# Shared expert placed behind the router, second barrier placed ahead of the row fetches, two rewritten order strings

**Profile.** How to read it: one execution, slowest core, us unless ns; L and a number is a source line. 1 busy time by engine, 2 the same in 40 slices (tenths; PEclk the granted TensorE clock), 3 DMA queues, 4 the chain that set the end, 5 groups by cost and what they waited for, 6 DMA issues and landing times.

```text
span 1919.6 us, 34344 instructions
## 1 busy us (share of the span) xinstructions
PE 1531.2 (80%) x13736; PEld 1129.2 (59%) x13736; DVE 1193.2 (62%) x3547; ACT 438.0 (23%) x873; POOL 200.5 (10%) x269
## 2 busy tenths in 40 slices
PE   5798788978766968977788833999747899979887
PEld 3476666766643846655555732988734456754646
DVE  4668677887855667573645651333347777768665
ACT  2221222112211123421234210222223201321101
POOL 0000000000000000010120132333351101010000
PEclk9889898998855989985899966999979999989989
DMA  8000000000000020000000008889720000000000
GB/s 329 9 1 1 1 5 1 1 1 1 9 5 1 1 105 1 2 8 1 8 2 2 4 8 300 276 274 281 233 70 22 19 5 18 23 23 1 4 0 8
DMA packets 44121, 99.03 MB, mean 52 GB/s; under 512 B 8312, under 2 KB 24240, under 8 KB 43088
## 3 DMA queue, kind: packets, MB, share of 16 engines
q1 hardware_dynamic: 35152, 68.01, 10.7%
q0 software_dynamic: 8256, 15.84, 3.0%
q10 hardware_dynamic: 576, 13.25, 1.7%
HBM read 86.78 MB, written 10.29 MB: 51 GB/s over the span
## 4 chain that ended last, share of the span: by engine, by line
PE 58%; DVE 24%; DMA 6%; issue 5%; ACT 5%; POOL 2%; PEld 1%; another core or an unknown queue 0%; POOLq 0%; SPq 0%; DVEq 0%; PEldq 0%
PE bank L651 26%; DVE nmaxw L1341 5%; PE bank L696 4%; PE bank L720 4%; PE bank L667 4%; PE bank L732 3%; PE bank L747 3%; DMA M<-xn,M 3%; ACT M L1120 3%; PE bank L882 2%; DVE M L1355 2%; PE bank L672 2%; DMA W<-in_ed 2%; DVE nt_tail L1307 1%; PE bank L728 1%
## 5 line engine op out<-in xcount | busy, mean ns | idle before, releaser
L651 PEld LDWEIGHTS bank<-xnT_all,W 128*128 128x128 f32 (+1 forms) x2624 | 326.4, 199 | 32.4 <-issue 12.6
L651 PE MATMUL bank<-xnT_all,W 128*128 128x112 f32 (+1 forms) x2624 | 333.1, 284 | 8.1 <-issue 3.2
L1341 DVE TENSOR_REDUCE nmaxw<-bank 112x4 f32<-112x1500 f32 x96 | 165.3, 1722 | 132.9 <-PE bank L696 132.3
L1120 ACT ACTIVATE M<-bank 125x1344 f32<-125x1344 f32 x96 | 124.0, 1291 | 260.5 <-PE bank L720 260.5
L651 PE MATMUL bank<-W,M 128*112 128x256 f32 (+2 forms) x544 | 149.9, 400 | 27.8 <-DVE M L1366 18.2
L651 PE MATMUL bank<-W,xnT_all 128*112 128x512 f32 (+4 forms) x416 | 145.9, 489 | 2.1 <-DVE sc L1658 1.2
L651 PE MATMUL bank<-M,W 128*96 128x128 f32 x1024 | 127.0, 278 | 5.1 <-DMA W<-in_ed 3.7
L651 PEld LDWEIGHTS bank<-M,W 128*96 128x96 f32 x1024 | 119.2, 166 | 16.7 <-DMA W<-in_ed 7.1
L1604 DVE COPY M<-bank 128x256 f32<-128x256 f32 x64 | 27.2, 425 | 160.6 <-PE bank L958 160.6
L603 POOL DMA_INDIRECT token<-tok_all,scat_all x64 | 60.4, 945 | 622.4 <-DVE slot_all L1581 602.0
L651 PEld LDWEIGHTS bank<-W,M 128*112 128x112 f32 (+2 forms) x544 | 92.6, 190 | 48.0 <-issue 19.2
(11 more groups left out here) (226 smaller groups left out, 2265.0 us busy)
## 6 DMA issues: line engine op xcount, KB each, us to landing
W<-in_eg SPq DMA_DIRECT2D x64, 384.0 KB, 3.8
W<-in_ed SPq DMA_DIRECT2D x64, 192.0 KB, 5.1
y<-M SPq DMA_DIRECT2D x64, 128.0 KB
W<-in_wc SPq DMA_DIRECT2D x1, 6672.0 KB, 30.0
W<-in_wa ACTq DMA_DIRECT2D x1, 6152.0 KB, 18.1
W<-in_wa ACTq DMA_DIRECT2D x1, 4096.0 KB, 29.6
W<-in_wb SPq DMA_DIRECT2D x1, 3584.0 KB, 11.0
cx<-in_ctxT SPq DMA_DIRECT2D x16, 187.5 KB
```

The lines of the kernel that those rows point to most:

```text
L651: last = nc.tensor.matmul(out, l, r, start=n == 0, stop=n == len(pairs) - 1)
L1120: L.probs_ready.by(nc.scalar.activation(L.PT[0:KP].rearrange("p g j t -> p g (j t)"), L.four[0:KP, :, 0:KJ * TQ], ACT.Exp))
L1341: L.nmax_ready.by(v.tensor_reduce(L.nmaxw[:, c, 16:128:32], L.four[0:TQ, :, 0:TK], AX_X, ALU.max, negate=True))
```

**Timings so far.**

| | before |
|---|---|
| median of 3 runs | 1927.47 us |
| lowest and highest | 1922.42, 1927.49 us |
| the profiled execution's own time | 1921.37 us |
| its span in the trace | 1919.6 us |
| TensorE busy | 1531.2 us (80%) |
| VectorE busy | 1193.2 us (62%) |
| ScalarE busy | 438.0 us (23%) |
| GpSimd busy | 200.5 us (10%) |
| mean granted TensorE clock | 0.891 |

**Computes.**

```python
# layer 1, feed-forward: x is all 896 tokens x 256, in order
probs = softmax(x @ router_w.T)                  # 64 experts
topk_w, topk_ids = top_k(probs, 8); topk_w /= sum(topk_w)
pos = cumsum(onehot(topk_ids))[...] - 1          # place of a token in its expert's list, over all tokens
idx = where(pos < 128, expert * 128 + pos, dropped)
x_buf[idx] = x[token]                            # 64 lists of up to 128 tokens
y = (silu(x_buf @ w_gate) * (x_buf @ w_up)) @ w_down
routed = sum over the 8 of y[idx] * topk_w
gu = x @ ws_gate_up
shared = (silu(gu[:, :192]) * gu[:, 192:]) @ ws_down
x = x + routed + shared
# layer 2, attention over the context, 16 heads
x = x + softmax(q(layernorm(x)) @ k(ctx).T / 4) @ v(ctx) @ Wo
```

**Change tried.** Four things are changed. In the last stage of phase A (route1) the shared expert's steps, gate and up (gu), the gated product (glu) and down (dn), leave the main stream and open the tail stream, behind a new step "given" at which TensorE waits for the block's slots; a rule is added for dn. At the second barrier GpSimd opens the barrier and writes the ones beside the values first, and then waits for the experts' stores and issues the 16 fetches; TensorE's wait for those ones moves from the head of phase C to the step q of each lane's first block. Both order strings are rewritten from end to end (only their first lines are shown).

```diff
-    "route1": ("lg gu ra rb rc pos pa pb0 pb1 pb2 pb3 pc glu dn", "res free"),
+    "route1": ("lg ra rb rc pos pa pb0 pb1 pb2 pb3 pc given", "gu glu dn res free"),
...
-              "route1": "dn",                       # FIRST_IN_O
+              "route1": None,
...
+    if stage == "route1" and name == "dn" and n % 2 == 0 and (s, "mlp2", n + 1, "tail", "free") not in done:
+        return False
...
 ORDER_A = (
-    "30000003003330333030030303030303030303030303030300033000000100000111303000103131310304333330301431031043043103"
+    "00300000000300333330303003030303030303030303003003030000030311100113301031331310010313413040304440333040401334"
...
 ORDER_C = (
-    "00330000030003033303330330300330303003030303030303030300033000000000000030031033310301301033131330134130040403"
+    "00000000000030033300333303333030030303003000030300300033000013030010030003011301131103303330030340033444304403"
...
@@ gpsimd, behind the experts
-            for r in range(RING):
-                pool.wait_ge(y_out[r], 16 * (E1 // RING + 1))
...
-            for L in lanes:
-                fetch(L, L.s)
             release()
             restart()
             for L in lanes:
                 ones_beside_values(L)
+            for r in range(RING):
+                pool.wait_ge(y_out[r], 16 * (E1 // RING + 1))
+            for L in lanes:
+                fetch(L, L.s)
...
@@ tensor, route1
                 logits(L, b, L.A, w("r1"), E1)
+                yield "pos"
+                L.mask_ready.wait(pe)
+                L.pos_sums.by(mm(L.A[0:TQ, 0:E1], [(const("before")[0:TQ, 0:TQ], L.r[1][:]), (ones[0:TQ, :], L.r[3][:])]))
+                yield "given"
+                L.slots_ready.wait(pe)
+
+            def route1_tail(L, b, n):
                 s3, d3 = w("s1", 2), w("d1", 2)
                 yield "gu"
                 gate_up(L, b, s3[:, :, 0:F1], s3[:, :, F1:2 * F1], FH, 1)
-                yield "pos"
-                L.mask_ready.wait(pe)
-                L.pos_sums.by(mm(L.A[0:TQ, 0:E1], [(const("before")[0:TQ, 0:TQ], L.r[1][:]), (ones[0:TQ, :], L.r[3][:])]))
                 yield "dn"
                 L.h_ready.wait(pe)
                 L.out_sums.by(mm(L.O[0:TQ, 0:DM], [(L.hT[0:FH, 2 + c, :], d3[0:FH, c, :]) for c in range(2)]))
-
-            def route1_tail(L, b, n):
                 yield from res_tail(L)
-                L.slots_ready.wait(pe)
...
@@ tensor, phase C
             def xattn(L, b, n):
-                yield from cross16(L, b, n, "xattn", w("q3"), w("k3"), w("v3"), w("o3"), L.vs_sums, L.qs_sums)
+                for name in cross16(L, b, n, "xattn", w("q3"), w("k3"), w("v3"), w("o3"), L.vs_sums, L.qs_sums):
+                    yield name
+                    if name == "q" and n == 0:
+                        pe.wait_ge(vconst, 11 + L.s)
...
-            pe.wait_ge(vconst, 12)
```

More of the change, by code:

```diff
@@ L117 @@
 T_TAKEN, T_FREED = ("turn", "logits", "gt", "zT"), ("taken", "lfree", "gfree", "zfree")
-FIRST_IN_O = {"attn0": "k", "ffn0": "d0", "attn1": "v", "mlp1": "f2a", "attn2": "k", "mlp2": "f2a", "route1": "dn",
+FIRST_IN_O = {"attn0": "k", "ffn0": "d0", "attn1": "v", "mlp1": "f2a", "attn2": "k", "mlp2": "f2a", "route1": None,
               "xattn": "k", "ffn2": "p0", "attn3": "v", "ffn3": "d0"}
@@ L235 @@
-ORDER_C = (
-    "00330000030003033303330330300330303003030303030303030300033000000000000030031033310301301033131330134130040403"
[L237 to L242, removed]
+    "00300000000300333330303003030303030303030303003003030000130311100113301031310310010313413040304440333040401334"
@@ new lines @@
+    "10304030043030033000030301300000101340100111430000110430001130000011010300001300013001003110100101001131000100"
+    "01043000030431000000010100313111100131013110013131434003043301303100041001413130314034041340333403301313033030"
+    "30003403101141413130101401113113111011134043104111400000001303043403033013414001304031141000043341044030330430"
+    "10333001333100033301130031111001010310331010010341300300430444030044300300044141000300004031010403000141401010"
+    "43301001010030103040003013300444104044001313140010143030000110113010110000000311013000000003300013001010301311"
@@ new lines @@
+    "10101310340344401141414331104430444430443444400434414033033313300343310343440343130334140303311430303340013434"
+    "33331303333333340314030315331333113120130344341041523303232354314340133442034444334330334445343453514333142143"
+    "13433331333134333311343430334143133443331434333433433333313343343433434431333433430243404004114344140114304304"
+    "43520303403104343403333033104324143043403403303510334433031343031444440423004320342344401444440504004343441054"
+    "44303303154410530230344014433030304134043030303030330001010303101333310331344441313410440142130303101122123121"
@@ new lines @@
+    "30553310013300110300033503333132133333134444434413240032434045431404343433100100001000110034111312431340440040"
+    "33333404340433330400333333500043340450404404330350303032303000032031315030130303030113030530530033353530304333"
+    "03043033043030133030013301030031140113401314031013110131314133010301401330400344430440040110304334443444100431"
+    "43113313333333340000400040004044344333333333331144130111111144444444")
+ORDER_C = (
+    "00000000000030033300333303333030030303003000030300300033000013030010030003011301131103303330030340033444304403"
+    "33030344033314310130401430130010033040310031103110130130113031110313100030131031031430431030300034314410441343"
+    "34001303144304130414133014014301414330441334303310314100100301301001143310110140004000043001341000340000000430"
+    "44340430304043003400444300303403044403030333044030304003003003300300010130303404303333333331301130303130313113"
+    "13110303033031331303033033030330300343333344304334434040430403031303113031103103131103031110341310304031030401"
+    "33103400030303434431331444033413041404440343431013130431344433313334004143441413303043104311430143413014304310"
+    "044031144343344033034040031341343143410310130033003030304141")
@@ L1210, in _ @@
                 ("attn0", "main"): attn0, ("attn0", "tail"): attn0_tail, ("ffn0", "main"): ffn0, ("attn1", "main"): attn1,
-                ("mlp1", "main"): mlp1, ("attn2", "main"): attn2, ("mlp2", "main"): mlp2, ("route1", "main"): route1})
+                ("mlp1", "main"): mlp1, ("attn2", "main"): attn2, ("mlp2", "main"): mlp2, ("route1", "main"): route1,
+                ("route1", "tail"): route1_tail})
             barrier(act)
```

**Predicted.** TensorE was taken to stand still for GpSimd at both barriers and elsewhere to wait mostly for VectorE in short pieces. Gains of 9 + 9 + 2 = 20 us took 1927.5 to about 1907 us, range 1882 to 1932 us.

**Outcome.** The kernel now needs 6.9% less time.

| | before | after |
|---|---|---|
| median of 4 runs | 1924.95 us | 1793.52 us |
| lowest and highest | 1919.11, 1927.49 us | 1786.23, 1794.84 us |
| ratio, 95% interval | | 0.9313 (0.9279 to 0.9348) |
| span of the profiled execution | 1919.6 us | 1784.4 us |
| TensorE busy | 1531.2 us (80%) | 1489.7 us (83%) |

The kernel is 131 us faster, where 20 us were forecast. VectorE's work is unchanged. TensorE has the same 13,736 matmuls and is busy 41.5 us less; the rest of the difference is idle time that is gone.

A forecast was written before the change was run, and what follows sets the result against it.

The forecast's parts named there:

- Nothing in the rows prices them; I take them as 2 us of gain: Rewritten order strings over the remaining 1,600 us of phases A and C: 2 us of gain, with a wide spread.
- the new strings, laid out for a clock that TensorE isn't always granted, pair the lanes worse: Long stages: 2% of 1,600 us or 32 us lost against 18 us gained, time 1941 us; chance of slower 0.14.
- The first barrier: Ahead of the experts: spread scatters end near 1149 us, shared expert's matmuls fill part of the wait; 9 us of gain.
- The second barrier: Ahead of phase C: opening it first lets keys and values be computed sooner, inside the 27.9 us wait; 9 us of gain.
- 20 us of earlier opening: Second barrier: both lanes' keys and values computed some 20 us sooner, but counted as 9 us of gain, not 20.
- the first lane's rows about 6 us sooner: Second barrier: fetches start some 5 us later, first lane's rows arrive about 6 us sooner, the second lane's no sooner.

**Why the prediction was right about the direction and wrong about the size.**

The forecast was 1907 us (1882 to 1932), as the sum of 9 us at the first barrier, 9 us at the second and 2 us for the rewritten order strings. Measured were 1793.5 us against 1925 us before, so it was wrong by 113 us.

**The step that failed: "Nothing in the rows prices them; I take them as 2 us of gain".** The main cause of the outcome is the rewritten order of phase A. The kernel before with this order string alone took 1827.4 us against 1923.2 us: 96 us of 130. The changed kernel with the old string put back took 1929.6 us, no faster than before. The gain is made mostly far ahead of the router: the last accumulation of layer 0's feed-forward block is reached at 592.2 and not 673.8 us, with as many matmuls behind it (4,780 and 4,778), and TensorE there is idle 42.1 us less and busy 39.5 us less. In every kernel that ran, this mark lay at 589 to 595 us by the new order (609 us with a pause put in) and at 668 to 674 us by the old one, whatever else was changed.

**What the page before could have said.** It did give the room, if not the price. TensorE was busy 893 us of phase A's 1158 us, so 265 us were idle, and only 17 of them belonged to the 33.1 us wait ahead of the experts, which lies across the end of the phase. VectorE was busy 756 us, so neither engine was busy throughout. The granted clock in phase A was 0.87, and from 527.5 to 627 us it was 0.54. The new string, together with the shared expert's move, took 70.7 us of idle time and 42 us of busy time out of phase A. Up to the end of layer 0 the waits of 1 to 2 us account for most of the idle time that is gone: 46 of them with 68 us in all before, 24 with 35 us after. A term with that much room and no price wants a wide range on the side of the gain; mine had 25 us below the median case.

**The counter-case, "the new strings, laid out for a clock that TensorE isn't always granted, pair the lanes worse", didn't happen.** The clock rose, from 0.87 to 0.92 in phase A. A pause of 9.5 us put into TensorE's stream of the changed kernel cost 13.4 us by the medians, and 12.0 us by the steps right behind it in the trace, 9.3 of waiting and 2.7 of slower matmuls. The clock went to 0.50 and was back at 1.00 within 9 us of work. So this idle stretch, put in, cost more than itself, and no lasting slow state followed it. That the clock in the slow order was low because of its waits fits this, but isn't shown; it wasn't tried by raising the clock without changing the order.

The Trainium skill, "TensorE: Matmul & The Clock Gate", section "Terms", puts the penalty at the time at reduced clock times (1 - K/N), with K/N the share of the clock that is granted, so half of the time at half clock. The stretch up to the end of layer 0 had 188 us at half clock before and 59 us after, and the page's rule gives an estimate of 64 us for the difference; TensorE's busy time fell by 39.5 us. The trace bears out the direction, and the measured figure is the smaller one: TensorE was busy in only 140 of the 188 us and in 49 of the 59, and half of that difference is 45 us.

**The first barrier: the mechanism was right, 9 us was about double.** The forecast said that three blocks' scatters queue up on GpSimd and that the last block's slots would find the queue empty with the shared expert placed behind the router and an order that spreads the scatters. They do: the last scatter starts 11.8 us behind the last slots, not 19.1. From the last matmul of the second MLP to the last scatter it was 48.6 us and is 43.8 us (1108.9 to 1157.5, 1001.0 to 1044.8), 5 us less. The shorter queue doesn't need both parts of the change: the last scatter is 11.7 us behind the last slots with the new order string alone and 12.5 us with the shared expert moved in the old order. But neither alone brings more than 1.3 of the 5 us (47.3 and 48.6 us from the second MLP to the last scatter). TensorE's wait ahead of the experts fell by 18.2 us, from 33.1 to 14.9; it was 21.3 us with the new string alone and 22.5 us with the move in the old order, so each does a part of it.

Moving the shared expert has no fixed worth. In the new order phase A is some 20 us shorter with it in the tail (22.0 in one pair of traces). In the old order, carried over with it in the tail, phase A is some 20 to 28 us longer than before.

**The second barrier: right that 20 us of earlier opening wouldn't be 20 us of gain, but the order of phase C was left out.** From the experts' last store to the end it is 23.8 us less in one pair of traces and some 15 us less in the middle of six, where 9 were forecast for the barrier. The forecast saw the first lane's rows about 6 us sooner. The first weighted sum starts 16.4 us behind the last store and not 25.9, 9.5 us sooner, and the fetches' chain sets the start, as forecast: a new wait of 13.6 us for the first lane's rows stands where the 27.9 us were. What was missed is the part of the order, for which the forecast had no term of its own but a share of the 2 us. With the old order of phase C the changed kernel took 1809.8 us, 16 us more: VectorE takes the lanes' fetched rows alternately, so the first lane waits 8.8 us for the second lane's fetches, and the first queries come at 1310.1 and not 1297.4 us. With the fetches put back ahead of the barrier and both new orders kept, the first queries come 9.1 us later behind the last store; the time was 7 us higher, with overlapping runs, so its worth in the whole kernel isn't shown.

**Open.** Which pairs of steps in the old order of phase A make the 42 us of idle time up to the end of layer 0 wasn't isolated. Two kernels that change from one order to the other between the early and the late stages of phase A took 1901.6 us (old first) and 1863.2 us (new first). With the old order first, phase A was only 2.7 us shorter than before, though its later part followed the new order. With the new order first, the early lead of 81 us was there, and half of it was lost again by the last scatter, behind the shared expert's move in an order not laid out for it. Their losses add up to 42 us more than the whole old order's, so a part's worth depends on what it is joined to.

**What to carry to other kernels.**

When a diff rewrites a static schedule, take it for a term that may be the largest, until the profile shows that there is no room. Take idle time of the busiest engine outside its few long waits, add the time that its lowered clock cost it, and let the range reach far into that on the side of the gain. A synchronisation opened sooner helps only with an order that uses it. Here the order that took the lane whose data came first to its end was the better one, and the same structural move gained in one order and lost in another.

**What the runs showed of the hardware.**

A wait of 9.46 us on TensorE halved the granted clock inside the wait, and the clock was at 1.00 again at most 8.6 us after the next matmul. The same 16 matmuls of 128x112 took 3.76 us at half clock and 2.04 us at the full one. 240 empty instructions on TensorE without a semaphore made no visible gap (0.15 us idle at that place with them and without), and the time stayed at 1793.2 us.
